# Batch 0's preparation ahead of batch 1's, 96-row one-pass products, and unit 0's stacks from SBUF

**Trace summary.** How to read it: one execution, slowest core, us unless ns; L and a number is a source line. 1 busy time by engine, 2 the same in 40 slices (tenths; PEclk the granted TensorE clock), 3 DMA queues, 4 the chain that set the end, 5 groups by cost and what they waited for, 6 DMA issues and landing times.

```text
span 588.3 us, 10184 instructions
## 1 busy us (share of the span) xinstructions
PE 511.8 (87%) x2770; PEld 315.3 (54%) x2770; DVE 380.2 (65%) x1106; ACT 305.1 (52%) x755; POOL 251.1 (43%) x426
## 2 busy tenths in 40 slices
PE   2999688999999998999798699989986869999990
PEld 1555344445545445545345353543433758999990
DVE  7351578688788687788377559977812445555663
ACT  2723146637747547548335553674752434666650
POOL 7342046355354353363163125377310025777451
PEclk9975589999999999999799899999977779999995
DMA  5059926807717527337506420657412001243123
GB/s 168 18 137 293 313 45 141 207 14 180 186 36 181 149 63 177 83 79 168 122 11 161 108 56 19 143 140 289 102 52 72 0 15 37 67 145 120 34 73 116
DMA packets 43447, 66.47 MB, mean 113 GB/s; under 512 B 14912, under 2 KB 27456, under 8 KB 43168
## 3 DMA queue, kind: packets, MB, share of 16 engines
q1 hardware_dynamic: 40384, 60.54, 39.9%
q0 software_dynamic: 2496, 5.13, 2.6%
q10 hardware_dynamic: 512, 0.13, 0.1%
HBM read 26.05 MB, written 16.95 MB: 73 GB/s over the span
## 4 chain that ended last, share of the span: by engine, by line
PE 65%; DVE 14%; DMA 8%; issue 6%; ACT 3%; SPq 3%; POOL 0%; ACTq 0%; DVEq 0%; POOLq 0%
PE bank L1408 13%; PE bank L1443 11%; PE bank L1429 9%; PE bank L1648 5%; PE bank L1336 5%; DVE m L1012 4%; DVE bank L1017 3%; DMA stack<-mrow 3%; PE bank L1640 3%; PE bank L1340 2%; ACT probs L787 2%; PE bank L1627 1%; DMA stack<-content 1%; PE bank L1452 1%; PE bank L1629 1%
## 5 line engine op out<-in xcount | busy, mean ns | idle before, releaser
L787 ACT ACTIVATE probs<-bank 128x512 f32<-128x512 f32 (+3 forms) x384 | 171.4, 492 | 142.9 <-PE bank L1429 140.6
L1408 PE MATMUL bank<-stack 120*128 120x512 f32 (+2 forms) x384 | 152.4, 406 | 18.2 <-DVE m L1017 8.0
L1429 PE MATMUL bank<-stack 121*128 121x512 f32 (+2 forms) x384 | 151.8, 423 | 6.3 <-DMA stack<-mrow 3.3
L676 POOL TENSOR_SCALAR_AFFINE_SELECT probs<-probs 128x128 f32<-128x128 f32 x256 | 72.3, 294 | 139.6 <-ACT probs L787 137.1
L1408 PEld LDWEIGHTS bank<-stack 120*128 120x128 f32 x384 | 74.9, 196 | 100.4 <-DVE m L1017 40.0
L1012 DVE TENSOR_REDUCE m<-bank 128x1 f32<-128x512 f32 x128 | 88.1, 688 | 19.8 <-PE bank L1408 19.1
L1429 PEld LDWEIGHTS bank<-stack 121*128 121x128 f32 x384 | 71.4, 193 | 52.1 <-ACT probs L787 30.8
L1017 DVE CUSTOM_DVE_ANT_0 bank<-bank,mask 128x128 f32<-128x128 f32 (+3 forms) x128 | 62.4, 506 | 35.1 <-PE bank L1408 34.3
L1443 PE MATMUL bank<-probs,vals 128*9 128x512 f32 (+3 forms) x768 | 82.0, 505 | 0.1
L1017 DVE CUSTOM_DVE_ANT_0 bank<-bank,mask,m 128x128 f32<-128x128 f32 (+3 forms) x128 | 71.0, 555 | 14.9 <-PE bank L1408 6.5
L1257 DVE TENSOR_TENSOR hid<-bank,sg 128x352 f32<-128x352 f32 x46 | 24.1, 524 | 35.0 <-ACT sg L904 27.8
(11 more groups left out here) (170 smaller groups left out, 736.6 us busy)
## 6 DMA issues: line engine op xcount, KB each, us to landing
stack<-rot_kh SPq DMA_DIRECT2D x64, 128.0 KB, 2.4
stack<-rot_qh SPq DMA_DIRECT2D x64, 128.0 KB, 2.4
stack<-content SPq DMA_DIRECT2D x16, 384.0 KB
stack<-rot_kl SPq DMA_DIRECT2D x32, 128.0 KB, 2.4
content<-probs SPq DMA_DIRECT2D x8, 512.0 KB, 5.4
stack<-rot_ql SPq DMA_DIRECT2D x32, 128.0 KB, 2.5
gu_in<-gate_up SPq DMA_DIRECT2D x8, 352.0 KB, 5.4
slot_x<-empty SPq DMA_DIRECT2D x4, 516.0 KB, 4.2
```

What stands on the lines that cost most here:

```text
L676: pool.affine_select(out=tri_p, in_=tri_p, compare_op=ALU.is_ge, fill=0.0, base=0, pattern=[[1, P]], channel_multiplier=-1).then_inc(maske ...
L787: act.activation(probs[c][:, j, p_off(c, kt):p_off(c, kt) + width], ST[(before(c, j) + kt) % len(ST)][:, at:at + width], ACT.Exp, scale=SC ...
L1408: pe.matmul(MX[n % len(MX)][:, 0:width], qs[p][0:QK, j, q0:q0 + P], ks[p][0:QK, j, k0:k0 + width], start=True, stop=True).then_inc(mx_done, 1)
L1429: pe.matmul(ST[n % len(ST)][:, 0:width], ks[p][0:QK + 1, j, P * kt:P * kt + P], qs[p][0:QK + 1, j, q0:q0 + width], start=True, stop=True). ...
```

**Timings so far.**

| what | value |
|---|---|
| median of 3 runs | 582.84 us (582.13 to 585.57) |
| the profiled execution | 590.04 us, span 588.3 us |
| PE (TensorE products) busy | 511.8 us (87%) |
| DVE (VectorE) busy | 380.2 us (65%) |
| ACT (ScalarE) busy | 305.1 us (52%) |
| POOL (GpSimd) busy | 251.1 us (43%) |
| chain that ended last | PE 65%, DVE 14%, DMA 8%, issue 6%, ACT 3%, SP queue 3% |

**Computes.**

```python
h = layernorm(x)                                  # (2, 1024, 128)
kv_c = h @ W_kv                                   # rank 32
kv_c = kv_c * rsqrt(mean(kv_c**2) + 1e-6) * g_kv
q_c = h @ W_q                                     # rank 64
k = concat(kv_c @ W_kdec, rope(h @ W_krope))      # per head 8 + 32
q = concat(q_c @ W_qdec, rope(q_c @ W_qrope))
v = kv_c @ W_vdec                                 # per head 8
a = softmax(causal(q @ k.T / sqrt(40))) @ v
x = x + a @ W_o
x = x + moe(layernorm(x))                         # 8 experts, width 352, top 2 of softmax router
```

**Modification.**

- Tokens of batch 0 (blocks 0 and 1 of 512) go through statistics, norm, transposes, latents, rotary and content products first; batch 1's blocks 2 and 3 follow, partly between the first thirteen maxima of unit 0, and the order of all five engines' programs is rewritten for it. Weight loads are issued by ScalarE.
- `W_kv`, `W_kdec` and `W_vdec` come three times side by side, so that the normed latents `kvs` have 96 rows (high, low, high) against weights `wks` and `wvs` (high, high, low): one fp32r product stands for the float32 products with 32 rows. `W_q` comes twice; the query latents' low part is made in place by VectorE (before by GpSimd, and then moved by a DMA).
- Heads are interleaved in the 128 rows of the rotary and content tiles. Unit 0's keys and content go from SBUF to the stack in full rows of 1,024 columns for all four heads, no longer through DRAM. Of the content four matrices are stored in DRAM and not six.
- The row of ones in the stacks comes by DMA, in the place of two memsets of 32 rows by GpSimd.

The diff, cut to its core:

```diff
-    con = nc.dram_tensor("content", (6, DH * H, B * T), F32, kind="Internal").ap()
+    con = nc.dram_tensor("content", (4, DH * H, B * T), F32, kind="Internal").ap()
...
-            for i in range(4):
+            def load_x(i):
                 sp.dma_start(xs[:, 4 * i:4 * i + 4, :], x[:, 4 * i:4 * i + 4, :]).then_inc(ld_x[i], 16)
-            sp.dma_start(wqkv[:, :], w_qkv).then_inc(ld_w, 16)
-            sp.dma_start(wkd[RQ:RQ + RKV, :], w_kdec).then_inc(ld_w, 16)
-            sp.dma_start(wvd[RQ:RQ + RKV, :], w_vdec).then_inc(ld_w, 16)
-            sp.dma_start(wqd[:, :], w_qdec).then_inc(ld_w, 16)
-            sp.dma_start(gkv[RQ:RQ + RKV, :], g_kv).then_inc(ld_w, 16)
+
+            load_x(0)
+            load_x(1)
+            sp.dma_start(wqr[:, :, :], w_qr[:, :, 0:P]).then_inc(ld_wr, 16)
             sp.dma_start(cos[:, :], cosT).then_inc(ld_tab, 16)
             sp.dma_start(sin[:, :], sinT).then_inc(ld_tab, 16)
+            load_x(2)
+            load_x(3)
+
+            sp.wait_ge(consts, 7)
+            for p in range(2):
+                sp.dma_start(ks[p][QK:QK + 1, :, :].rearrange("p j (h t) -> p (j h) t", h=NC).bitcast(F32),
+                             one[:, :].bitcast(F32).rearrange("p (o t) -> p o t", o=1).to_broadcast([1, HG * NC, CH]))\
+                  .then_inc(ks_ones, 16)
...
-            def load_latents(i):
-
-                sp.wait_ge(qcl_ok, i + 1)
-                c = slice(CH * i, CH * i + CH)
-                sp.dma_start(qcT[RQ:2 * RQ, c].bitcast(F32), qcl[:, c]).then_inc(ld_qc[i // NC], 16)
-
-            load_latents(0)
-            load_latents(1)
-
-            def store_content(i):
-
-                for a in range(2):
-                    sp.wait_ge(conl, 2 * i + a + 1)
-                    high_rows = (con[0:3:2], con[3:5])[a][:, :, CH * i:CH * i + CH].rearrange("k p t -> p k t")
-                    sp.dma_start(high_rows, con_h[a][i % 2].rearrange("p (o t) -> p o t", o=1)
-                                 .to_broadcast([P, 2, CH])).then_inc(con_st[a], 16)
-                    sp.dma_start(con[(1, 5)[a], :, CH * i:CH * i + CH], con_l[a][i % 2]).then_inc(con_st[a], 16)
+            def store_content(b):
+
+                for a in (1, 0):
+                    for lo in range(2):
+                        sp.wait_ge((conh, conl)[lo][a], NC * (b + 1))
+                        sp.dma_start(con[2 * a + lo, :, T * b:T * b + T],
+                                     (con_h, con_l)[lo][a][b][:, :].bitcast(F32)).then_inc(con_st[a], 16)
 
             def load_content(v):
 
                 p, b, g = v % 2, v // G, v % G
                 wait(sp, st_done, PER_UNIT * (v - 1))
                 for a in range(2):
-                    sp.wait_ge(con_st[a], 64 * (b + 1))
-                    if v < 2:
-                        sp.wait_ge(ks_ones, v + 1)
-                    src = con[3 * a:3 * a + 3, :, T * b:T * b + T].rearrange("k (d h) t -> (k d) h t", h=H)
-                    sp.dma_start((ks, qs)[a][p][3 * R:QK, :, :].bitcast(F32),
-                                 src[:, g * HG:g * HG + HG, :]).then_inc(ld_con[p], 16)
+                    sp.wait_ge(con_st[a], 32 * (b + 1))
+                    src = con[2 * a:2 * a + 2, :, T * b:T * b + T].rearrange("k (d h) t -> (k d) h t", h=H)[:, g:H:G, :]
+                    for r, n, k in ([(0, 2, 0), (0, 1, 2)], [(0, 1, 0), (0, 2, 1)])[a]:
+                        sp.dma_start((ks, qs)[a][p][3 * R + DH * k:3 * R + DH * (k + n), :, :].bitcast(F32),
+                                     src[DH * r:DH * (r + n), :, :]).then_inc(ld_con[p], 16)
...
+            def first_keys():
+
+                sp.wait_ge(h_ready, NC)
+                for k, lo in ((0, 0), (2, 0), (1, 1)):
+                    if lo:
+                        sp.wait_ge(l_ready, NC)
+                    sp.dma_start(ks[0][R * k:R * k + R, :, :].bitcast(F32), rot[0][lo][:, :].bitcast(F32))\
+                      .then_inc(ld_k0, 16)
+
+            def first_content(a):
+
+                for k, lo in ([(0, 0), (2, 0), (1, 1)], [(0, 0), (1, 0), (2, 1)])[a]:
+                    sp.wait_ge((conh, conl)[lo][a], NC)
+                    sp.dma_start((ks, qs)[a][0][3 * R + DH * k:3 * R + DH * k + DH, :, :].bitcast(F32),
+                                 (con_h, con_l)[lo][a][0][0:P:G, :].bitcast(F32)).then_inc(ld_first, 16)
...
-            for j in range(HG):
-                load_rotary(0, j, 0)
-            store_content(0)
-            store_content(1)
+            first_keys()
+            first_content(1)
             load_rotary(0, 0, 1)
-            load_latents(2)
-            load_latents(3)
+            first_content(0)
+            for j in range(1, HG):
+                load_rotary(0, j, 1)
             sp.wait_ge(wk_full, 8)
             load_rot(1)
-            load_content(0)
-            for j in range(1, HG):
-                load_rotary(0, j, 1)
-            for i in (2, 3):
-                store_content(i)
...
+                    if (u, s) == (0, 3):
+                        store_content(1)
...
-            pool.wait_ge(consts, 8)
-            for p in range(2):
-                if p:
-                    pool.wait_ge(ks_ones, p)
-                pool.memset(ks[p][96:P, :, :].bitcast(F32), 1.0).then_inc(ks_ones, 1)
-            pool.wait_ge(ks_ones, 2)
...
+            def later_norm(i):
+
+                pool.wait_ge(rrd, i + 1)
+                pool.wait_ge(tpd, i - 1)
+                for t in range(4 * i, 4 * i + 4):
+                    pool.tensor_scalar(xn[:, t - TB, :], xs[:, t, :], mv[:, t, 0:1], rstd[:, t:t + 1],
+                                       ALU.subtract, ALU.mult).then_inc(xn_late, 1)
+
+            def keys_low(i):
+
+                c = slice(CH * (i % 2), CH * (i % 2) + CH)
+                pool.wait_ge(kvh_ok, i + 1)
+                pool.tensor_tensor(out=kvs[mid, CH * i:CH * i + CH], in0=kvn[mid, c],
+                                   in1=kvs[mid, CH * i:CH * i + CH].bitcast(F32), op=ALU.subtract).then_inc(kvs_ok, 1)
 
             low_weights(0)
-            for i in range(2):
-                low_latents(i)
-            for i in range(4):
-                rotary_sum(0, i)
-                rotary_low(0, i)
-
-            for i in (2, 3):
-                low_latents(i)
+            pool.wait_ge(wqdh_ok, 1)
+            pool.tensor_tensor(out=wqdl[:, :], in0=wqd[0:RQ, :], in1=wqdh[0:RQ, :].bitcast(F32),
+                               op=ALU.subtract).then_inc(wqdl_ok, 1)
+            later_norm(2)
+            rotary_sum(0, 0)
+            rotary_low(0, 0)
+            rotary_sum(0, 1)
+            rotary_low(0, 1)
+            rotary_sum(0, 2)
+            pool.wait_ge(s_ready, 3)
+            keys_low(0)
+            pool.wait_ge(kvs_ok, 1)
+            rotary_low(0, 2)
+            rotary_sum(0, 3)
+            pool.wait_ge(s_ready, 4)
+            keys_low(1)
+            pool.wait_ge(kvs_ok, 2)
+            rotary_low(0, 3)
+            pool.wait_ge(l_ready, 4)
+            keys_low(2)
+            pool.wait_ge(kvs_ok, 3)
+            keys_low(3)
+            pool.wait_ge(kvs_ok, 4)
...
+            roots(0)
+            roots(1)
+            turned_in(0)
+            high_weights(0)
+            latents_high(0)
+            squares(0)
+            roots(2)
+            turned_in(1)
+            act.wait_ge(ld_w, 16 * 4)
+            act.activation(wqdh[:, :], wqd, ACT.Copy).then_inc(wqdh_ok, 1)
+            squares(1)
+            latents_high(1)
+            roots(3)
+            act.wait_ge(gscaled, 2)
+            for w, ws in ((wkd, wks), (wvd, wvs)):
+                act.activation(ws[:, :], w[kv, :], ACT.Copy).then_inc(wks_hi, 1)
+            high(0, 0)
+            kv_roots(0)
+            high(0, 1)
+            keys_high(0)
+            high(0, 2)
+            keys_high(1)
+            content_high(1, 0)
+            content_high(1, 1)
+            high(0, 3)
+            content_high(0, 0)
+            content_high(0, 1)
+            turned_in(2)
+            turned_in(3)
+            squares(2)
+            squares(3)
+            latents_high(2)
+            latents_high(3)
+            values(0)
+            values(1)
+            kv_roots(1)
+            keys_high(2)
+            keys_high(3)
+            content_high(1, 2)
+            max_copy(0, 0)
+            max_row(0, 0)
+            content_high(1, 3)
+            content_high(0, 2)
+            max_copy(0, 1)
+            max_row(0, 1)
+            content_high(0, 3)
+            values(2)
+            values(3)
+            high_weights(1)
...
-                            act.wait_ge(con_st[a], 128)
+                            act.wait_ge(con_st[a], 64)
...
+            def latents_low(i):
+                c = slice(CH * i, CH * i + CH)
+                dve.wait_ge(qch_ok, i + 1)
+                dve.tensor_tensor(out=qcT[RQ:2 * RQ, c], in0=QQ_BANK[i][RQ:2 * RQ, :],
```

(326 more changed lines are left out.)

184 lines of the change are left out of this document (97 added, 87 removed).

**Estimate beforehand.** Serial preparation ahead of unit 0 was taken as the bound: 26 us sooner at the first score, 18 to 20 left at the exponent pass, minus 2 for stores, stated as 17 to 19 saved of 582.84; 565.0 us, range 558 to 574.

**Outcome.** Run time went up by 4.1%.

The changed kernel is slower: 610.25 us median of 6 runs (605.91 to 611.52) against 586.33 us (582.13 to 591.36) for the kernel before on the same chip, a ratio of 1.0413 with a 95% interval of 1.037 to 1.0456. Its profiled execution took 605.91 us, its fastest, and that of the kernel before 590.04 us, nearly its slowest; so the two spans, 604.0 and 588.3 us, show 16 of the 24 us. All ratios here come from fast runs alone, so they are not quite the quotient of the medians beside them.

The account below looks back on a forecast made before the run.

Parts of the forecast that it names:

- 0.02 for slower: Whole kernel: the chance given to the changed kernel being slower by over 1%; faster by over 1% had 0.92.
- From there on the span is TensorE's, the change does not touch it.: After unit 0's start, with TensorE busy 19.18 of 20 us at 110 to 130 us: work unchanged, only starting earlier.
- First score product at 36 us: Preparation ahead of unit 0: a VectorE and GpSimd chain remains, so the first score product comes 26 us sooner.
- What is given back between the first score and the first exponent product: Inside unit 0's first thirteen maxima: six batch 1 operations cost 4 us, with as much again in cross-engine waits.
- The store of batch 1's content, 2 us: Inside unit 0: stores of batch 1's content now land there and ScalarE waits for them, costing 2 us.
- The stated danger, the low clock in unit 0: Unit 0's dense products: 30 us at half clock, with the store wait, would eat the whole gain, ending at 586 us.
- covered mostly idle time: Kernel before: its low TensorE clock was said to fall mostly on idle time, such as 0.50 at 60 to 63 us.
- 18 to 20 us at the exponent pass: Start of unit 0's exponent pass: the saving left from 26 us after batch 1's operations and cross-engine waits.

**Why the prediction was wrong.**

The forecast was 565 us, 18 us faster, with 0.02 for slower; measured were 610.25 us against 586.33, 4.1% slower (1.037 to 1.0456).

**Main cause: loads that read every fourth partition.** The change interleaves the four heads of a unit in the rotary tiles, so each 128 KB load into a stack reads 32 partitions four apart in place of 32 neighbours. With nothing but this done to the kernel before, it took 602.06 us against 584.71 (ratio 1.0313). With only the rotary rows put back side by side in the changed kernel, its four-head key loads split up again for that, it took 585.59 us against 584.71 (1.0008). In the changed kernel's trace such a load landed 4.0 us (keys, high part) to 4.5 us (queries, high part) after issue in place of 2.4, by the median. By themselves, 1.5 MB in twelve loads took 12.02 us from every fourth partition and 9.35 us from neighbours (160 GB/s with the DMA engines busy 0.99 of the time, against 206 with 0.91). Three loads of 512 KB from 128 partitions into 32, which the change uses for unit 0's keys, took 15.32 us for the same bytes. The forecast had no term for any load and never asked which partitions they read. What inside the chip makes the spread source slow was not isolated; that every second partition took 11.47 us says that it is not the step of four alone.

The Trainium skill, page "SBUF — State Buffer", section "Door 1: The DMA port swizzle (why `[64,N]` ≈ `[32,N]`)", counts the ports that a transfer's partitions reach. By that count every fourth of 128 partitions reaches all 16 ports where 32 neighbours reach 8, so the source side should lose nothing; the measurement differs (12.02 against 9.35 us), and it decides.

**"From there on the span is TensorE's, the change does not touch it."** This step failed most: it put the cost of the change in the loop over units at nothing, and 19 of the 20 us by which the changed trace lags at the end of attention were lost there. The intervals between the middles of units 0 to 4 grew from 40.1, 41.0, 44.0 and 41.2 us to 44.5, 46.1, 49.1 and 45.9. With the rotary rows side by side they were 45.5, 41.2, 43.2 and 40.6, so 15 of the 19 us go with those loads (one trace of each kernel); the first interval stays long without them, and why was not isolated. TensorE, busy 19.18 of 20 us at 110 to 130 us in the kernel before, hid how little slack the loads had: while the sync queue issues them it asks for 128 KB every 0.62 us, about 211 GB/s, and by themselves such loads were served at 206 GB/s from neighbours and at 160 from every fourth partition. Then even the 2 KB row of maxima, issued by ScalarE, is late: TensorE's products waited 11.9 us for it, 3.3 before. The other half is the clock. Between the middles of units 0 and 4 TensorE's products were idle for 15.2 us and not 5.2, and busy for 170.3 us and not 161.1, with a granted clock of 0.94 and not 1.00. The clock fell behind such waits, as at 158.96 us, after 1.60 us of waiting for a row of maxima: busy 2.40 of the 4 us to 160 us, then at 0.69 for the next four. The interleaving alone, done to the kernel before, brings both parts (idle 11.3 us, busy 168.6 us, clock 0.97).

**First score product at 36 us.** The forecast added up VectorE's and GpSimd's operations of 0.69 and 1.27 us, and that sum was about right: the last content load was issued at 36.92 us. What failed is the load behind it, put at nothing; it landed after 19.37 us, and the first product came at 56.38 us, 6 us sooner than before and not 26. With neighbouring rows it still came at 51.64 us. The rest lies mostly with unit 0's six content loads from SBUF, which write 8 partitions each: 768 KB of such loads took 14.5 us by themselves, with half of the DMA engines busy (share 0.48 to 0.50, 63 to 66 GB/s). With three quarters of their bytes left out the first product came at 43.44 us, behind TensorE's own work on batch 1, and the kernel took 577.36 us against 584.12 (0.9892).

The Trainium skill, page "DMA: Bandwidth & Descriptors", section "Why a DMA increments its semaphore by 16 and not by 1", says that the number of DMA engines of a transfer is the largest up to 16 that divides the outermost sizes of both sides; that makes 8 for a load into 8 partitions. The share of 0.48 to 0.50 agrees.

**What is given back between the first score and the first exponent product.** Forecast at 6 to 8 us for batch 1's operations among the maxima; it was 12.63 us against 9.03, 3.6 us more. The mechanism was right, the size too large.

**The store of batch 1's content, 2 us.** Right: in the changed kernel ScalarE waited 1.8 us for it in unit 0. It grows when the rest gets faster. With the rotary rows put back ScalarE waited 6.3 us, and moving this store ahead by one step of the queue's order brought the kernel from 1.0008 to 0.9932 of the one before, some 4 us, with intervals that overlap a little.

**The stated danger, the low clock in unit 0, came in part.** The forecast had it as the way to 586 us. From the first score product to the middle of unit 0 the granted clock was 0.71 over 41.1 us, against 0.78 over 34.7 us before, and from 84 to 97.5 us TensorE was busy 13.3 of 13.5 us at 0.50 where the kernel before had 1.00. From the first exponent product to the middle of unit 0 its products were busy 26.0 us and not 22.3, which covers the 2.7 us of lead that were lost there. With the rotary rows put back the clock was 1.00 from 76 to 88 us; with only the interleaving done to the kernel before it was 0.50 from 92 to 98 us, so this fall goes with the slow loads too. It is no cause beside the main one: putting the rotary rows back undid it together with the whole loss of 4%. Nor had the low clock before "covered mostly idle time": from 37 to 56 us it was 0.59 with TensorE busy all 19 us.

**Two sums.** 18 to 20 us at the exponent pass less 2 us for the store makes 16 to 18 us and not 17 to 19; that moves the forecast by 1 us. And 30 us spent at half clock cost at most 15 us (an estimate: the same products at 1.00 take half of that time), so with the gain of 16 to 18 us they would have ended near 580 to 582 us and not at 586.

**So where did the expected gain go?** With the main cause away the kernel equals the one before. Its first score product was 11.0 us ahead, the first exponent product 7.1, the middle of unit 0 3.9, and by the middle of unit 1 it was 1.5 us behind. Loads into 8 partitions kept the start from coming sooner, the late store took part of the lead, and 5.4 us went between the middles of units 0 and 1, which no run explains. The first two, each eased alone, gave back 1.1% and 0.7% of the time (577.36 and 580.72 us against 584.12). That both together would have given the forecast's 565 us was not tried. Loads of content in pieces of 16 and 8 stack rows are slower too (21 us against 12 for 1.5 MB), and with pieces of 24 rows the 10 us waits for the row of maxima left the chain, but the kernel took 586.19 us against 584.12: those waits were covered.

**What to carry to other kernels.**

Cost a transfer by the partitions at both ends, not by its bytes: 1.5 MB took 9.35 us from 32 neighbours into 32, 12.02 from every fourth partition, and 768 KB took 14.5 us into 8 partitions at a time. Before a layout is changed to make fewer loads at one place, list every other load that reads it: here it made three loads of unit 0's twelve key loads, which were slower for the same bytes, and slowed the 180 rotary loads that were left. And bulk loads that are issued about as fast as they are served, though "off the path", are a limit for the small loads beside them, on another queue too (TensorE's products waited 11.9 us for 2 KB rows, 3.3 before); read the DMA share and the time to landing beside the busy shares. Compare the granted clock stretch by stretch: over the whole executions it was 0.906 and 0.917, and yet half of the loss in the loop, 9.2 of 19.2 us, was products that took longer.

**What the runs showed of the hardware that was not expected.**

Reading every second partition was nearly as slow as reading every fourth (11.47 and 12.02 us against 9.35). Loads of 128 partitions into 32 were the slowest of the four ways tried to move 1.5 MB to 32 rows at a time (109 GB/s with the DMA engines 0.95 busy), though they need a quarter of the issues. For rows in DRAM their distance hardly mattered (11.82 and 12.17 us), the cut into pieces did (21.25 and 20.71 us with 16 and 8 stack rows a load in place of 24). And a wait of 10 us on the chain that ended last could be removed three times over without a gain.
